# Zero stores of a slot table and of two tables of sums, taken from a larger source in longer pieces

## The diff under test

A tile `blank` of 128 partitions x four rows (4 * 276 elements, 4416 bytes a partition, at the place of the later `ys`) is set to zero by VectorE ahead of its other memsets. The slot table is then cleared with partition p storing rows 47p to 47p + 46 as one run: eleven pieces of four rows (4416 bytes) and, in a second DMA, one piece of three rows (3312 bytes); before, each of the 47 tiles had one row of 1104 bytes per partition. The first tables of sums are cleared likewise, each partition storing nine neighbouring rows in three pieces of 3072 bytes, where there were nine of 1024 bytes. The scatter waits for both parts of the fill, and the first result tile waits for the zeros of the sums, because it overwrites their source. The bytes stored are the same.

```diff
+ZR = 4
...
+        blank = area(3776, ZR * ROW)
...
-            sp.dma_start(slots_dram.rearrange("(t p) n -> p t n", p=P), spread(zeros[:, :], 1, TL)).then_inc(s_fill, 16)
+            fill = slots_dram.rearrange("(p t) n -> p (t n)", p=P)
+            most = TL // ZR * ZR * ROW
+            sp.dma_start(fill[:, 0:most].rearrange("p (t n) -> p t n", n=ZR * ROW), spread(blank, 1, TL // ZR)).then_inc(s_fill, 16)
+            sp.dma_start(fill[:, most:], blank[:, 0:TL % ZR * ROW]).then_inc(s_fill, 16)
...
             for a in range(NA):
-                sp.dma_start(sums_dram[0][a][:, :].rearrange("(t p) n -> p t n", p=P),
-                             spread(zeros[:, 0:D], 1, NT + 1)).then_inc(s_zero, 16)
+                rows = sums_dram[0][a][:, :].rearrange("(p t) n -> p (t n)", p=P).rearrange("p (t n) -> p t n", n=3 * D)
+                sp.dma_start(rows, spread(blank[:, 0:3 * D], 1, (NT + 1) // 3)).then_inc(s_zero, 16)
...
-                pool.wait_ge(s_fill, 16)
+                pool.wait_ge(s_fill, 32)
...
                 def result(i):
                     dve.wait_ge(s_l2, TL * f + i + 1)
+                    if f == 0 and i == 0:
+
+                        dve.wait_ge(s_zero, 16 * NA)
...
+            dve.memset(blank, 0.0)
             dve.memset(zeros[:, :], 0.0)
```

## The computation

```python
def moe(x):                                   # 1024 x 256
    shared = silu_and_mul(x @ shared_gate_up_w.T) @ shared_down_w.T
    shared = shared * sigmoid(x @ sgate_w.T)
    w = softmax(x @ gate_w.T)                 # 16 experts
    topk_w, topk_ids = top_k(w, 4)
    for e in range(16):
        coef = sum(where(topk_ids == e, topk_w, 0))
        acc += (silu_and_mul(x @ w13[e].T) @ w2[e].T) * coef[:, None]
    return shared + acc

x = x + 0.5 * moe(layernorm(x))
x = x + attention(layernorm(x))
x = x + 0.5 * moe(layernorm(x))
```

## Baseline

| | |
|---|---|
| median of 3 runs | 513.88 us (509.74 to 517.96) |
| profiled execution's own time | 513.91 us |
| its span | 512.0 us |
| mean granted TensorE clock | 0.956 of full speed |
| busy: TensorE matmul / VectorE / ScalarE / GpSimd | 454.1 / 240.2 / 121.4 / 226.3 us |
| DMA moved in all | 65.44 MB |
| zero store of the slots | 1 issue, 6486 KB, 27.2 us from issue to landing |
| zero stores of the first sums | 2 issues, 1152 KB each |
| expert weights W13 / W2 | 4 issues of 1408 KB / 1 issue of 3072 KB |

### Profiler output for the unedited kernel

How to read it: one execution, slowest core, us unless ns; L and a number is a source line. 1 busy time by engine, 2 the same in 40 slices (tenths; PEclk the granted TensorE clock), 3 DMA queues, 4 the chain that set the end, 5 groups by cost and what they waited for, 6 DMA issues and landing times.

```text
span 512.0 us, 7123 instructions
## 1 busy us (share of the span) xinstructions
PE 454.1 (89%) x1945; PEld 308.8 (60%) x1949; DVE 240.2 (47%) x708; ACT 121.4 (24%) x352; POOL 226.3 (44%) x188
## 2 busy tenths in 40 slices
PE   5959709999999999988996988999799999999981
PEld 3635405667767777753466974555467777777741
DVE  5571002245545554428578648421245555444526
ACT  3300000122222222221664642100122222222200
POOL 0037760035656666640025401766227666666640
PEclk9999957999999999998999999999889999999986
DMA  8999991068888676654000000322236667566656
GB/s 265 339 335 388 321 373 62 0 161 160 160 156 138 107 109 112 95 72 142 1 0 0 2 2 8 107 97 99 84 71 108 107 111 113 100 116 106 92 75 220
DMA packets 56308, 65.44 MB, mean 128 GB/s; under 512 B 5456, under 2 KB 52432, under 8 KB 56272
## 3 DMA queue, kind: packets, MB, share of 16 engines
q1 hardware_dynamic: 39664, 43.62, 29.9%
q0 software_dynamic: 16608, 21.37, 25.1%
HBM read 31.20 MB, written 33.77 MB: 127 GB/s over the span
## 4 chain that ended last, share of the span: by engine, by line
PE 63%; DMA 16%; issue 7%; DVE 6%; SPq 5%; ACT 1%; POOL 1%; POOLq 0%; DVEq 0%
PE ps L382 17%; PE ps L400 12%; DMA sums<-ar,idx 9%; PE ps L357 7%; PE ps L335 7%; PE ps L340 5%; SPq L257 4%; PE ps L368 3%; PE ps L389 3%; PE ps L455 3%; DMA WS<-wsh 2%; DMA xs<-slots 2%; DMA back<-sums 2%; PE ps L302 2%; PE ps L536 1%
## 5 line engine op out<-in xcount | busy, mean ns | idle before, releaser
L749 POOL DMA_INDIRECT sums<-ar,idx x94 | 145.4, 1547 | 137.9 <-DVE ar L926 57.4
L382 PE MATMUL ps<-W,ar 128*128 x376 | 129.5, 468 | 2.8 <-ACT ar L617 2.1
L400 PE MATMUL ps<-W,ar 88*128 x376 | 97.5, 381 | 3.3 <-DVE ar L919 3.3
L735 POOL DMA_INDIRECT slots<-XR,pos x64 | 62.9, 983 | 74.0 <-DMA slots<-zeros 32.2
L913 DVE SCALAR_TENSOR_TENSOR ar<-ps,xs,ar 128x176 f32<-128x176 f32 x94 | 37.7, 401 | 99.2 <-ACT ar L622 93.2
L382 PEld LDWEIGHTS ps<-W,ar 128*128 128x128 f32 x376 | 64.7, 192 | 25.0 <-issue 5.4
L622 ACT ACTIVATE ar<-ps 128x176 f32<-128x176 f32 x94 | 29.9, 318 | 178.5 <-PE ps L382 176.6
L400 PEld LDWEIGHTS ps<-W,ar 88*128 88x128 f32 x376 | 64.0, 190 | 9.9 <-issue 4.6
L357 PE MATMUL ps<-WS,ar 128*128 128x256 f32 (+1 forms) x192 | 47.6, 393 | 16.6 <-issue 15.5
L357 PEld LDWEIGHTS ps<-WS,ar 128*128 128x128 f32 (+1 forms) x192 | 36.8, 195 | 33.0 <-issue 26.3
L335 PE MATMUL ps<-XT,WS 128*128 128x512 f32 x96 | 52.3, 673 | 4.9 <-DMA WS<-wsh 4.9
(11 more groups left out here) (130 smaller groups left out, 391.7 us busy)
## 6 DMA issues: line engine op xcount, KB each, us to landing
xs<-slots SPq DMA_DIRECT2D x94, 138.0 KB
slots<-zeros SPq DMA_DIRECT2D x1, 6486.0 KB, 27.2
W<-w SPq DMA_DIRECT2D x4, 1408.0 KB
back<-sums SPq DMA_DIRECT2D x16, 256.0 KB, 3.1
W<-w SPq DMA_DIRECT2D x1, 3072.0 KB
sums<-zeros SPq DMA_DIRECT2D x2, 1152.0 KB
sums<-zeros SPq DMA_DIRECT2D x18, 128.0 KB
sums<-ar,idx POOLq DMA_INDIRECT x94
```

Source lines behind the costliest of these rows:

```text
L382: mm = pe.matmul(ps[:, 4 + i % 2, 0:2 * FE], xt[i % 2][:, k * P:(k + 1) * P], w, start=k == 0, stop=k == KD - 1)
L400: mm = pe.matmul(ps[:, 2 + i % 2, 0:D], ht[i % 2][:, c * P:(c + 1) * P], w, start=c == 0, stop=c == 1)
L735: pool.indirect_dma_start(out=slots_dram[:, :], out_offset=bass.IndirectOffsetOnAxis(ap=pos[:, t, r:r + 1], axis=0), in_=XR[:, t, :], in_o ...
L749: pool.indirect_dma_start(out=sums_dram[f][a][:, :], out_offset=bass.IndirectOffsetOnAxis(ap=idx[:, i:i + 1], axis=0), in_=ys[i % NY], in_ ...
```

## Measured

New time over old: 0.9837, so faster.

The changed kernel takes 506.38 us (median of 10 runs, 501.0 to 513.38), the kernel before 514.85 us beside it (median of 10, 509.1 to 524.55). The ratio is 0.9837 with a 95% interval of 0.9779 to 0.9896, so the change is faster by 1.6%, about 8.4 us.

A forecast was written before the change was run, and what follows sets the result against it. It took transfers to bound the first 77 us. The fill's 2.3 us, 1 to 2 us from its slow end and about 1 us from the sums made 4 to 5 us saved: 509 us, between 501 and 515.5.

The forecast's parts named there:

- The rate: Slot fill: longer zero pieces move at 386 instead of 339 GB/s, so 6486 KB take 16.8 instead of 19.1 us.
- its slow end: The slow end of the slot fill, which may add 1 to 2 us to the fill's saving of 2.3 us.
- the positions bound its start: First-layer scatter: could start after 29.2 us, when its positions are ready, instead of 33.37; moves by at most 4.2 us.
- The sums: Clearing the first tables of sums: the 2304 KB of zeros gain about 1 us.
- the second gap: TensorE's wait from 61.26 to 76.73 us, read as ScalarE's instructions waiting behind bulk transfers and ending with them.
- How the saving reaches the end: After 76.73 us everything hangs on TensorE; if the second gap ends with the traffic, the whole saving arrives.
- VectorE's larger memset: VectorE at the start: the larger memset costs about 1 us while it waits for x.
- The strongest way to a slower end: Long zero pieces delay ScalarE's instructions and scatter packets; gap ends after 76.73 us; 3 us more makes 517; slower 0.05.

## Looking back

### Why the prediction was right, and where its reasons were wrong

The main cause of the measured gain (514.85 to 506.38 us, ratio 0.984) is the longer piece of the slot fill: with 4416 bytes a piece the fill moves 393 GB/s from 12.8 to 25.6 us, where it moved 339 with 1104 bytes. So the shared weights that stand behind it land earlier and TensorE's third unit starts at 32.85 instead of 36.78 us, and the scatter that waits for the fill starts at 30.09 instead of 33.37 us. With the fill alone changed the ratio was 0.984, the whole gain; with the sums' zeros alone it was 1.003.

**The time and its size.** The prediction was 509 us, a gain of 4 to 5 us; the time came out 506.38 us, inside the range given (501 to 515.5 us), with a gain of about 8.4 us. The direction and the fill's part in it were right, the size was too small. That the time lies in the range is in part luck: the way by which the saving was to reach the end is not the one that the runs show.

**The rate.** The prediction took 386 GB/s, the rate of the W13 loads, for the longer zero pieces, and expected the fill to shorten by 2.3 us (2.4 with 1024 bytes to the KB), or by 3.3 to 4.3 with its slow end. It measured 393 GB/s over the stretch, the third unit started 3.9 us earlier, and the scatter, which waits for the fill, 3.3 us earlier. This term came out as forecast. In two more traces with the new fill the scatter waited for its positions instead, ready at about 29.7 us, and started at 30.55 and 30.61 us; that the positions bound its start is what the prediction had said. Worked out from the packet counts of that stretch, 3927 packets at a mean share of 1.118 of 16 engines were 58 ns each before, and 1149 at 1.027 are 183 ns now: four times the bytes in 3.1 times the time. The Trainium skill (DMA: Bandwidth & Descriptors, Specifications) gives 512 bytes as the least transfer for the full rate. By that rule the pieces of before, at 1104 bytes, had nothing to gain from length; this trace differs, 339 against 393 GB/s, and the measurement decides.

**The places.** The prediction put all of the fill's change down to length and didn't price the new places. They cost: the kernel before, with each partition storing one long run in 1104-byte pieces, moved only 270 GB/s in the same stretch and took 1.5% longer. The larger pieces more than make up for it.

**The sums.** The prediction gave them about 1 us. They gave none that can be measured (ratio 1.003, 0.996 to 1.010), and no run shows the second gap ending with the bulk transfers, which is what this term needed.

**The second gap.** Here a step failed. The prediction read TensorE's 15.47 us gap as ScalarE's instructions waiting behind the bulk traffic, ending with it, and made the whole saving reach the end through that. With W2 and the sums' zeros held back the DMA engines stood at a share of 0.23 from 61 to 77 us, and ScalarE still waited 19.11 us and went on at 76.02 us. With the scatter held back, and the bulk transfers at a full share, no activation waited longer than for its matmul (one execution). So the stall of the first layer needs GpSimd's scatter. The scatter is not enough by itself: in the second layer the same 32 scatters run beside the same units, and ScalarE waits 7.11 us at most; there no bulk transfers move and GpSimd pauses twice until its scatters have landed, and which of the two matters was not tested.

The end of the stall lies near the landing of the scatter, but not at a fixed distance from it. The first load of tile rows needs the whole scatter landed. ScalarE's last wait that the profile puts down to something remote ended 0.07 to 0.62 us before this load in seven traces, but 1.0 us after it with the weights first and 3.0 us after it with the scatter late; in the kernel before, the longest wait, of 22.56 us, ended 3.7 us before it. The profile's two instruction queues show no packet between 36 and 100 us in the kernel before, so its rows give no sign of instructions that wait behind the traffic; the profile doesn't say which engines these queues serve. The Trainium skill (Runtime: NRT & Kernel Launch, Instruction fetch mechanics) says that each engine fetches its program in 16 KiB blocks over a DMA queue of its own; the trace agrees in so far as one of the two queues moved 18 packets of 16 KB each. By which way the scatter holds ScalarE and VectorE was not found.

**How the saving reaches the end.** The prediction had one way, an earlier end of the gap by the whole 4 to 5 us. In the profiled executions the gap ended at 76.36 instead of 76.73 us, only 0.4 us earlier, and yet the first tile started 7.0 us earlier, at 93.66 instead of 100.69 us. The runs point to two ways. First, units finished before the stall need not be done after it: 3.9 us of earlier weights, and 1.6 us because the third unit's matmuls take 1.98 us at a granted clock of 1.00 instead of 3.57 us at 0.55, are 5.5 us, about one unit (5.16 us). In the kernel before the gap stood in front of the sixth unit's product, in the changed kernel in front of the seventh's. From the load of tile rows to the first tile it was 21.6 us before, 17.1 and 13.9 us in two traces of the changed kernel. Second, the scatter lands 2 to 2.5 us earlier. With the weights made late again and the scatter left early, the first tile started at 100.53 us (100.69 before) and the gain was gone; with the weights first and the fill of before, 0.987 of the time was left; with the weights early and the scatter 4.0 us later than before, 0.996. So the gain needs the early weights, and a scatter as late as that seems to take part of it back. How much each gives by itself is not sized: the intervals are half a per cent wide or more to either side, the kernel with late weights came out 1.5% slower than before for a reason that was not found, and the runs with late weights and with the late scatter were made on a chip on which the changed kernel was not run.

**What cost nothing.** VectorE's larger memset cost nothing that can be seen, as predicted: the positions for the scatter were ready at 28.89 us in the profiled execution and at 29.72 us in a second trace of the changed kernel, against 29.17 us in the kernel before. The strongest way to a slower end, long pieces that hold up the scatter's packets, did not show: the scatter took about as long from its first issue to the load of tile rows, 46.5 us, as before, 45.7.

### What to carry to other kernels

A zero store in front of the queue is paid for by all that stands behind it in the same queue and by all that waits for its table, so make its pieces longer (not only its runs: one long run per partition in 1104-byte pieces was slower, 270 instead of 339 GB/s), or put the small load that the next work needs ahead of it: moving 1.4 MB of weights in front of the unchanged fill gave 1.3% alone. When a gap ends at about the time when two streams end, hold back one stream at a time: here the share of busy DMA engines pointed at the bulk transfers, and it was without the scatter that the gap went. Then look for a place where that stream runs and the gap is missing: the second layer has the same scatter and no such gap, so a second condition is still to be found.

### What the runs showed of the hardware

- The same bytes in 1104-byte pieces moved 339 GB/s when each tile's rows lay side by side in DRAM, and 270 and then 227 GB/s when each partition stored its own run of 47 rows; with 4416-byte pieces in these same runs it was 393 GB/s.
- Beside the 32 scatters of 128 rows each of the first layer (about 45 us from the first issue to the landing), ScalarE stood still for up to 26.75 us, for some 23 us of it with its input ready, and in the same execution VectorE for 15.35 us; without the scatter the same instructions followed their matmuls at once. In the second layer, with the same 32 scatters, two pauses of GpSimd and no bulk transfers, ScalarE's longest wait was 7.11 us.
- After 4.91 us in which TensorE stood still, the next four matmuls took 3.57 us, at a granted clock of 0.55 (for the most part the lower of its two levels, 1.2 GHz). After a wait of 1.25 us they took 1.98 us, at 1.00 (2.4 GHz).
